# Summing the exponentials of narrow attention units on VectorE, where ScalarE summed each block as it made it

## The edit

In the narrow units the four exponentials of ACT no longer carry a sum. DVE forms the four sums with one `tensor_reduce` over the unit's 4 x 129 exponentials at the beginning of `invert`, and the reciprocal waits for it by a semaphore. The wide units are as they were.

```diff
@@ exps (ACT)
                 act.wait_ge(s_max, hp * 4 + u + 1)
                 for k in range(4):
+                    block_sums = {"accum_out": sums[u][:, k:k + 1]} if i else {}
                     ins = act.activation(px[u][:, k, 0:W + 1], px[u][:, k, 0:W + 1], ACT.Exp, bias=negm[u][:, k:k + 1], scale=-1.0,
-                                         accum_out=sums[u][:, k:k + 1])
+                                         **block_sums)
                 ins.then_inc(s_exp, 1)
@@ invert (DVE)
             def invert(hp, u):
+                i, bh, W = unit(u)
                 dve.wait_ge(s_exp, hp * 4 + u + 1)
+                if not i:
+                    dve.tensor_reduce(sums[u][:], px[u][:, :, 0:W + 1], AX.X, ALU.add).then_inc(ev("narrow_sums"), 1)
+                    dve.wait_ge(ev("narrow_sums"), hp * 2 + u - 1)
                 dve.reciprocal(rec[u][:], sums[u][:]).then_inc(s_rec, 1)
```

## The computation

```python
def _L0_cond_ref(x, attn_bias, mask, g_in, null_attn_bias, null_kv, Wq, Wkv, Wo, g_out):
    ...
    q = (xn @ Wq).reshape(b, n, H, DH).transpose(0, 2, 1, 3) * scale
    k, v = ...                      # one key and value head, with a null key and value put in front
    sim = jnp.einsum('bhid,bjd->bhij', q, k)
    sim = sim + bias
    sim = jnp.where(causal_mask, neg, sim)
    sim = jnp.where(mask_p[:, None, None, :], sim, neg)
    attn = jax.nn.softmax(sim, axis=-1)
    out = jnp.einsum('bhij,bjd->bhid', attn, v)
    out = out.transpose(0, 2, 1, 3).reshape(b, n, INNER)
    out = out @ Wo
    return layernorm(out, g_out)
```

## Baseline

| what | value |
|---|---|
| time, median of 3 runs (lowest to highest) | 439.97 us (436.72 to 440.62) |
| profiled execution: its own time, its span | 438.15 us, 436.4 us |
| mean granted TensorE clock in it | 0.953 |
| busy PE, DVE, ACT, POOL | 362.5, 318.2, 245.3, 159.4 us |
| first attention | about 20 us to 148 us of the span |
| busy PE, DVE, ACT, POOL from 40 to 130 us | 76.22, 70.80, 69.34, 47.48 of 90.00 us |

### One profiled run, no edit

One profiled execution on the slowest core, in us unless ns is written; L12 is line 12 of the kernel. 1 busy time (PEld: TensorE's weight loads), 2 busy tenths in 40 slices (PEclk: granted clock), 3 DMA queues, 4 the chain that ended last, 5 costly groups with the idle time before them and its releaser, 6 DMA issues.

```text
span 436.4 us, 7611 instructions
## 1 busy us (share of the span) xinstructions
PE 362.5 (83%) x2626; PEld 289.5 (66%) x2626; DVE 318.2 (73%) x834; ACT 245.3 (56%) x751; POOL 159.4 (37%) x122
## 2 busy tenths in 40 slices
PE   2957988878989877476969589968598999999996
PEld 1645655645668865345758478858487878888885
DVE  6488698867673467998787974537859989986564
ACT  2367677769895547255748336456646524536431
POOL 2134554565554012746685766221250040130000
PEclk9989899999999998696989979989999999999999
DMA  6711011011100110000000003004103100000001
GB/s 175 211 33 27 29 32 42 20 34 35 44 15 2 39 47 2 0 2 0 2 0 1 2 1 115 13 2 126 44 0 86 42 2 0 2 2 1 2 9 41
DMA packets 20869, 13.93 MB, mean 32 GB/s; under 512 B 2392, under 2 KB 19936, under 8 KB 20832
## 3 DMA queue, kind: packets, MB, share of 16 engines
q1 hardware_dynamic: 16016, 10.25, 8.2%
q10 hardware_dynamic: 4816, 3.21, 2.5%
HBM read 12.92 MB, written 0.52 MB: 31 GB/s over the span
## 4 chain that ended last, share of the span: by engine, by line
PE 48%; DVE 20%; POOL 11%; issue 9%; ACT 7%; SPq 3%; DMA 1%; DVEq 0%; POOLq 0%; ACTq 0%
PE ps L1294 4%; PE ps L1608 4%; PE ps L1616 4%; DVE px L812 4%; PE ps L1311 4%; POOL px L354 3%; POOL px L385 3%; PE ps L1583 3%; PE ps L1488 3%; PE ps L1587 3%; POOL qrT L380 3%; PE ps L1588 2%; PE ps L1584 2%; PE ps L1276 2%; PE ps L1613 2%
## 5 line engine op out<-in xcount | busy, mean ns | idle before, releaser
L354 POOL TENSOR_TENSOR px<-px,rec 128x1024 f32<-128x1024 f32 (+1 forms) x32 | 52.0, 1626 | 66.9 <-DVE rec L825 66.9
L701 ACT ACTIVATE oT<-ps,weight_stat 128x512 f32<-128x512 f32 x56 | 38.2, 686 | 50.6 <-PE ps L1584 50.4
L467 ACT ACTIVATE px<-px,negm 128x129 f32<-128x129 f32 (+1 forms) x128 | 56.7, 450 | 12.0 <-DVE negm L820 11.6
L1187 DVE SCALAR_TENSOR_TENSOR oT<-ps,weight_stat,oT 128x512 f32<-128x512 f32 x56 | 41.7, 749 | 22.8 <-ACT oT L701 19.3
L385 POOL TENSOR_TENSOR px<-px,rec 128x1024 f32<-128x1024 f32 (+1 forms) x16 | 30.4, 1902 | 36.6 <-DVE rec L1015 36.6
L1311 PE MATMUL ps<-pt,v_sb 128*64 128x128 f32 x384 | 28.0, 280 | 14.9 <-DVE pt L833 9.7
L1311 PEld LDWEIGHTS ps<-pt,v_sb 128*64 128x64 f32 x384 | 20.7, 136 | 26.6 <-DVE pt L833 16.1
L812 DVE CUSTOM_DVE_ANT_0 px<-ps,bias 128x128 f32<-128x128 f32 (+1 forms) x128 | 37.9, 352 | 0.0
L1294 PE MATMUL ps<-identf,px 128*128 128x128 f32 x192 | 29.2, 291 | 4.1 <-POOL px L354 4.0
L833 DVE COPY pt<-ps 128x512 f32<-128x512 f32 x32 | 22.0, 689 | 13.6 <-PE ps L1294 13.4
L1294 PEld LDWEIGHTS ps<-identf,px 128*128 128x128 f32 x192 | 22.5, 148 | 12.8 <-issue 9.6
(11 more groups left out here) (244 smaller groups left out, 956.3 us busy)
## 6 DMA issues: line engine op xcount, KB each, us to landing
wraw<-in_L_ffn_w SPq DMA_DIRECT2D x12, 192.0 KB, 2.7
bias<-in_fside_16xSxS ACTq DMA_DIRECT2D x7, 256.0 KB, 2.7
bias<-in_fside_16xSxS ACTq DMA_DIRECT2D x7, 128.0 KB, 2.2
k_rot<-in_L_ffn_w SPq DMA_DIRECT2D x2, 448.0 KB, 3.4
kv_sb<-in_L_ffn_w SPq DMA_DIRECT2D x2, 448.0 KB, 3.4
kv_sb<-in_L_ffn_w SPq DMA_DIRECT2D x4, 192.0 KB, 3.2
x_sb<-in_x SPq DMA_DIRECT2D x2, 256.0 KB, 3.0
wq_full<-in_L_cond_Wq SPq DMA_DIRECT2D x1, 512.0 KB, 4.7
```

The source lines that it names most:

```text
L354: pool.tensor_tensor(px[u][:, :, 0:W], px[u][:, :, 0:W], rec[u][:].unsqueeze(2).to_broadcast([P, 4, W]), ALU.mult).then_inc(s_norm, 1)
L467: ins = act.activation(px[u][:, k, 0:W + 1], px[u][:, k, 0:W + 1], ACT.Exp, bias=negm[u][:, k:k + 1], scale=-1.0, accum_out=sums[u][:, k:k ...
L701: act.activation(gate[n % NBUF], ps[:, 2 * (n % 2), :], ACT.Silu, scale=st[n // (2 * FG) % 2][:, 2, s:s + 1]).then_inc(ev("gate_ready"), 1)
L1187: dve.scalar_tensor_tensor(out=up[n % NBUF], in0=ps[:, 2 * (n % 2) + 1, :], scalar=st[n // (2 * FG) % 2][:, 2, FG + s:FG + s + 1], in1=gat ...
```

## Timing with the edit

Run time went up by 1.1%.

The changed kernel takes 444.16 us (median of 4 runs, 443.2 to 445.44) against 439.0 us before (4 runs, 436.72 to 440.62). The ratio is 1.0112, with a 95% interval of 1.0073 to 1.0151: slower by 3.2 to 6.6 us. The table ahead of the prediction has 439.97 us for the kernel before; with a fourth run its median is 439.0.

A forecast was written before the change was run, and what follows sets the result against it. PE and DVE were taken to set the pace in turn, with POOL's wide multiplications between. Reductions on the path summed to 4.35 us, lowered for slack to 3.8 us: 443.8 us, range 439.5 to 448.5.

The forecast's parts named there:

- the 16 reductions on DVE: Narrow units: DVE gains 16 reductions over 516 columns, 10.4 us in all, of which 4.35 us were counted on the path.
- That nothing ACT saves lies on the path: Narrow units: ACT loses four accumulator reads of 0.194 us, at most 0.78 us a unit, none counted on the path.
- The other side of the forecast: From 110 to 130 us ACT's queue holds the pace: 4.7 us back, 435.3 us; faster by over 1% had chance 0.04.
- The size of one reduction, 0.65 us net: A narrow unit's reduction on DVE, overlapping its neighbours but with the reciprocal waiting for it: 0.65 us net.
- Where DVE also does steps of the weights' quantisation: DVE is the chain, reductions count in full: 0.6 us at 54, 1.3 between 60 and 70, 0.65 at 83.
- the reduction of unit 2, counted as hidden there: Unit 2's reduction mostly falls where DVE then idles for PE; at 83 us 0.65 us was counted.
- The last three pairs: Unit 3's reduction, ahead of a copy and row maximum, partly comes through: 0.25 us each at 99 and 113, 0.65 at 129.
- slack would swallow a little: Over the whole sum: some slack absorbs a little of the 4.35 us, leaving 3.8 us.
- one reduction of the first pair: At 37 us: one reduction counted in full, 0.65 us.

## Looking back

### Why the prediction was right, and which of its terms were not

The forecast was 443.8 us (439.5 to 448.5), slower by 3.8 us; measured were 444.16 us, 5.2 us more than the 439.0 before. That the totals are so near is in part luck: the forecast stood on 439.97 us, the median of three runs, which a fourth lowered by 0.97 us.

**The main cause is the 16 reductions on DVE.** A pair of heads has two wide units (0 and 1, untouched) and two narrow ones (2 and 3), whose sums moved. With the reductions alone, ACT's sums kept, the kernel took 445.79 us against 439.06; with ACT's sums alone dropped it took 439.04. The prediction read this from the profile: the inverse of a narrow unit (one over its four sums) came after DVE's next `add`, not after ACT's exponentials. In the trace before that holds for 12 of the 16 narrow units; DVE waited for ACT in the first two pairs, once each (0.50 and 0.35 us), and twice in the eighth (0.85 and 1.72 us). In the eighth it costs nothing: from unit 1's inverse to the last `mix` it is 13.18 us with ACT's sums and without.

**That nothing ACT saves lies on the path: right but for 0.12 us.** The four narrow exponentials became 1.27 us long together, where one had started 0.38 to 0.40 us after the other with sums. Of that, 0.12 us reached the path, in the first pair: up to the second pair the kernel took 20.36 us with the reductions and without ACT's sums, and 20.48 us with both. The other side of the forecast, that ACT's busy queue held the pace over the last three pairs and would give 4.7 us back, is refuted by the run without ACT's sums: from unit 1 of the fifth pair to unit 1 of the eighth it took 40.38 us, 40.39 before.

**The size of one reduction, 0.65 us net: right.** It takes 0.684 us, and the inverse starts 0.72 us after it. Where DVE also does steps of the weights' quantisation, up to the fifth pair, and so is itself the chain, this came through as forecast: 0.58 us from the second pair to the third (forecast 0.6) and 1.33 us from the third to the fourth, both units in full (forecast 1.3). From the fourth to the fifth it was 1.01 us (forecast 0.65): the reduction of unit 2, counted as hidden there, isn't; with it alone that stretch took 0.34 us more than before.

**The last three pairs: the mechanism right, the size too small.** Forecast were 0.25, 0.25 and 0.65 us, where no quantisation step fills DVE's gap; measured were 0.78, 1.05 and 0.78, together 2.61 us, 40.39 to 43.00. In the middle one 0.27 us are a pause of DVE inside an `add`, whose cause stays open. The step that failed was to price the late reduction along DVE's own queue only, as far as DVE's next free moment: it named the row maximum behind the reduction, but put no price on what waits for it, and none on POOL. The runs showed three things beside that queue:
- The reduction also stands ahead of the next wide unit's row maximum, so ACT's exponentials and the wide unit's inverse come late. With the collision beside POOL, told next, taken out, the three pairs still took 42.30 us, and the wide unit's inverse then waited for ACT's last exponential.
- POOL's multiplication, started by the late inverse, now runs when DVE wants to copy the null scores; that copy lasts 0.58 instead of 0.17 us. With the copy made by another operation, which lasts 0.15 us there, 0.70 us came back in three pairs.
- The two units don't add. With unit 2's reduction alone the three pairs took 40.52 us, with unit 3's alone 41.90, with both 43.00, against 40.39 with neither. That unit 2's falls into idle time, as forecast, holds only while unit 3's hasn't filled that time: POOL's late multiplication holds back the bias mask behind it, the addition that masks the bias, and the next pair's `add` waits for that.

A later idea, that the late inverse was what cost and DVE's own time was harmless in these pairs, is not settled. With the inverse first and an equal reduction behind it the kernel took 444.94 us and the three pairs 42.31, where the idea had 41.0. But the reduction then pushed the row maximum beside POOL's multiplication, where it lasted 0.53 us instead of 0.13 to 0.16, on the chain: about 0.4 of the 0.64 us a pair that were lost. How much of the 2.61 us is due to the late inverse alone stays open.

The prediction also took 0.55 us off its sum because slack would swallow a little, without a row that shows it. The traces show no such slack: from the second pair to the eighth the terms add up to 3.7 us, and 5.53 were measured.

**The first pairs: a term hidden by the clock.** For one reduction of the first pair 0.65 us was forecast, and in the two traces the stretch up to the second pair is 0.22 us shorter after the change (20.36 against 20.58). Before, the granted clock dropped there (us from and to, then busy time of PE, weight loads, DVE, ACT and POOL, then the granted clock: 0.71 and 0.86):

```profile
26.00:30.00 4.00, 1.76 (x8) 1.57 (x8) 3.19 (x18) 2.08 (x8) 2.78 (x2) 0.71 0.30 73
30.00:34.00 4.00, 4.00 (x37) 3.02 (x36) 2.14 (x14) 3.19 (x11) 1.89 (x2) 0.86 0.00 0
```

In the changed kernel it was 1.00 in both. With ACT's sums dropped and no reductions, also at the full clock there, the stretch takes 19.51 us. So the reductions cost 0.85 us there (20.36 less 19.51), 0.72 of them already at the inverse of unit 2, whose reduction the sum had counted as hidden (3.71 us after that of unit 1, against 2.99); and the clock had cost the kernel before about 0.95 us (20.58 less 19.51, less the 0.12 us of ACT's sums). The run with the reduction behind the inverse bears this out: with ACT's sums kept and the clock full here, it went from unit 1's inverse to unit 2's in 3.11 us, against 3.99 before. In these two executions that gain stood against the last three pairs, which were sized 1.5 us too small, so that the two traces differ by 5.1 us. How often the clock drops there in the unprofiled runs isn't known.

### What to carry to other kernels

Before moving a small sum from a side engine to another, look at which engine the consumer really waits for: here ACT's sums cost almost nothing, since the inverse mostly waited for DVE's queue, and every operation put into that queue delays all that is behind it. An operation in an in-order queue must be followed to each consumer of what stands behind it (here row maximum, exponentials, multiplication, bias mask), and two additions that each fit into the same gap don't fit together. When totals differ by about one per cent, compare stretches between the same two instructions, and look at the granted clock of each before using them.

### What the runs showed of the hardware that was not expected

A small DVE operation can be held up by POOL, and it shows as a longer operation and not as idle time. The copy of 4 null scores a partition lasts 0.17 us alone, and 0.58 or 1.37 us when POOL's multiplication is running; the row maximum, with two SBUF inputs, lasts 0.13 to 0.17 us, and 0.53 beside POOL; a reduction of the same 4 scores lasted 0.15 us beside it. Each of the three long ones ends within 0.03 us of POOL's multiplication. The Trainium skill, "SBUF — State Buffer", section "Who interferes with whom", says that a DVE copy in its two-port mode, and a DVE operation with two SBUF inputs, contend with GpSimd for a shared port pair, which a copy in that mode or GpSimd holds for a whole instruction, and that `tensor_reduce` never contends on this chip. These three measurements agree with it; in which mode the copy ran, no trace shows.

The granted TensorE clock dips in every trace kept here, and not always at the same place. Before the change PE was idle for 2.39 us ahead of a group of eight transposes that then took 1.94 us, at the lower of the clock's two levels (1.2 of 2.4 GHz; the granted clock from 28.2 to 30.2 us was 0.50). In the changed kernel PE was idle for 2.36 us at the same place, and the group took 1.07 us at the full clock:

```profile
28.23 1.94 PE L1294 MATMUL ps<-identf,px 128*128 128x128 f32 x8 [2.39 <-POOL px L354]
27.66 1.07 PE L1299 MATMUL ps<-identf,px 128*128 128x128 f32 x8 [2.36 <-POOL px L354]
```

The first row is the kernel before, the second the changed one. This dip is worth 0.87 us on the eight transposes alone, about a sixth of the effect measured here.
